# The time-mix stage of a four-layer block, in finer steps and in another order on every engine

### What is the reference?

```python
xa = _ln(x, ln1_w, ln1_b)
sx = concat([state[:, 1:2] - xa[:, :1], xa[:, :-1] - xa[:, 1:]], axis=1)
xxx = tanh((xa + sx * maa_x) @ maa_w1).reshape(b, l, 5, 32)
xxx = einsum('blfd,fde->blfe', xxx, maa_w2)
xm = xa[:, :, None] + sx[:, :, None] * (maa_stack + xxx)
xk, xw, xv, xr, xg = (xm[:, :, j] for j in range(5))
w = exp(-exp(time_decay + tanh(xw @ td_w1) @ td_w2))
r, k, v, g = xr @ Wr.T, xk @ Wk.T, xv @ Wv.T, silu(xg @ Wg.T)
def step(s, rkvw):                      # scan over the 64 tokens, 32 heads of 8
    a = k_t[..., :, None] * v_t[..., None, :]
    out = einsum('bhi,bhij->bhj', r_t, u * a + s)
    s = a + w_t[..., :, None] * s
    return s, out
og = group_norm(out) * gn_w + gn_b
x1 = x + og * g @ Wo.T
xc = _ln(x1, ln2_w, ln2_b)
sx2 = concat([state[:, 0:1] - xc[:, :1], xc[:, :-1] - xc[:, 1:]], axis=1)
rr = sigmoid((xc + sx2 * ffn_maa_r) @ Wfr.T)
kk = square(relu((xc + sx2 * ffn_maa_k) @ Wfk.T))
return x1 + rr * (kk @ Wfv.T)
```

### What does the change do?

The lists of steps of GpSimd, ScalarE, VectorE and TensorE in the time-mix stage are put in another order. Several steps are cut in two or more: the mixed streams into one step each on GpSimd and on VectorE, the products of the scan from pairs into single ones, `shift`, the group norm, the second layer norm's addition and statistics, and its two mixed inputs on VectorE, and the feed-forward's gate on ScalarE and TensorE. The instructions, their shapes and the SBUF and PSUM tiles stay the same; a few waits follow the new cuts. SyncE's list is as before.

```diff
--- before.py
+++ after.py
@@ -870,21 +870,15 @@
                 g.tensor_copy(xa[:, :, :, 0], edge[:, :, 1, bass.ds(NB * (i - 1), NB)]
                               ).then_inc(edge_ready, 1)
 
-            def mixed(i, f):
-                pool.wait_ge((k_ps, td1_ps, v_ps, r_ps, g_ps)[f], i)
-                pool.wait_ge(tf_ready, 2 * F * i + 2 * f + 2)
-                g.tensor_tensor(
-                    xm[f][:].rearrange("p c (b s) -> p c b s", s=S),
-                    tf[f][:].rearrange("p c (b s) -> p c b s", s=S), xa[:, :, :, 1:S1],
-                    ALU.add).then_inc(xm_ready, 1)
-
-            def mixed_early(i):
-                for f in range(3):
-                    mixed(i, f)
-
-            def mixed_late(i):
-                for f in range(3, F):
-                    mixed(i, f)
+            def mixed(f):
+                def step(i):
+                    pool.wait_ge((k_ps, td1_ps, v_ps, r_ps, g_ps)[f], i)
+                    pool.wait_ge(tf_ready, 2 * F * i + 2 * f + 2)
+                    g.tensor_tensor(
+                        xm[f][:].rearrange("p c (b s) -> p c b s", s=S),
+                        tf[f][:].rearrange("p c (b s) -> p c b s", s=S), xa[:, :, :, 1:S1],
+                        ALU.add).then_inc(xm_ready, 1)
+                return step
 
             def late_setup(i):
                 if first_trip(i):
@@ -925,6 +919,7 @@
                 reciprocal_deviation(ln2, ln2_s, i)
 
             def back_edge(i):
+                pool.wait_ge(xk2_ready, 2 * i)
                 pool.wait_ge(xr2_ready, 2 * i)
                 pool.wait_ge(sx2_ready, i)
                 g.nop(nofuse=True)
@@ -949,11 +945,12 @@
                     g.sem_inc(next_cleared, 1)
 
             pr.staggered(pool, [
-                (0, back_edge), (2, front_edge), (1, read_out(0)), (1, read_out(1)),
-                (1, read_out(2)), (0, gate), (1, read_out(3)), (2, late_setup), (2, mixed_early),
-                (2, mixed_late), (0, back_norm), (0, back_shift),
-                (3, front_norm), (1, read_out(4)), (1, read_out(5)), (1, read_out(6)),
-                (2, initial), (1, read_out(7)), (0, final), (1, clear_following)])
+                (3, clear_following), (2, front_edge), (1, read_out(0)), (1, read_out(1)),
+                (1, read_out(2)), (0, gate), (0, back_edge), (2, mixed(0)), (2, mixed(1)),
+                (2, mixed(2)), (2, mixed(3)), (2, late_setup), (0, back_norm),
+                (1, read_out(3)), (1, read_out(4)), (0, back_shift), (3, front_norm),
+                (1, read_out(5)), (1, read_out(6)), (2, initial), (1, read_out(7)),
+                (2, mixed(4)), (0, final)])
 
         @block.scalar
         def _(act_e):
@@ -1079,6 +1076,8 @@
                 act_e.wait_ge(rk_ready, i + 1)
                 act_e.wait_ge(fv_ps, i)
                 s.activation(kk[:], rk[:], ACT.Square).then_inc(kk_ready, 1)
+
+            def ffn_gate(i):
                 act_e.wait_ge(fr_ps, i + 1)
                 act_e.wait_ge(mo_ready, i)
                 s.activation(tr[:], bank(PS, 3, [NP, D]), ACT.Tanh, scale=0.5
@@ -1086,9 +1085,9 @@
 
             pr.staggered(act_e, [
                 (1, decay), (0, gathered), (2, front_turned), (0, square), (0, deviation),
-                (1, late_setup), (1, receptance), (2, shift_tanh), (0, group_norm),
-                (2, decay_in), (1, gate), (0, back_normalise), (2, decay_out),
-                (0, back_turned), (2, key), (3, front_normalise), (0, ffn_in), (2, value)])
+                (1, receptance), (2, shift_tanh), (0, group_norm), (0, back_normalise),
+                (2, decay_in), (0, back_turned), (2, decay_out), (0, ffn_in), (1, gate),
+                (2, key), (2, value), (0, ffn_gate), (3, front_normalise), (1, late_setup)])
 
         @block.vector
         def _(dve):
@@ -1126,6 +1125,8 @@
                 dve.wait_ge(tf_ready, 2 * F * i)
                 v.tensor_tensor(sx[:], xa[:, :, :, 0:S], xa[:, :, :, 1:S1], ALU.subtract
                                 ).then_inc(sx_ready, 1)
+
+            def shifted_in(i):
                 dve.wait_ge(sx_ready, i + 1)
                 dve.wait_ge(w1_ps, i)
                 for c in range(DC):
@@ -1134,29 +1135,27 @@
                         scalar=pr.col(f"{L}maa_x", c), in1=xa[:, c, :, 1:S1],
                         op0=ALU.mult, op1=ALU.add).then_inc(xx_ready, 1)
 
-            def mix(f0, f1):
-                def step(i):
-                    for f in range(f0, f1):
-                        dve.wait_ge(w2_ps, F * i + f + 1)
-                        dve.wait_ge(xm_ready, F * (i - 1) + f + 1)
-                        for c in range(DC):
-                            v.scalar_tensor_tensor(
-                                out=tf[f][:, c, :],
-                                in0=bank(PS, (6, 7, 4, 5, 6)[f], [DC, T])[:, c, :],
-                                scalar=pr.col(f"{L}maa_stack", 2 * f + c),
-                                in1=sx[:, c, :, :].rearrange("p b s -> p (b s)"),
-                                op0=ALU.add, op1=ALU.mult).then_inc(tf_ready, 1)
-                return step
-
-            def products(j0):
+            def mix(f):
+                def step(i):
+                    dve.wait_ge(w2_ps, F * i + f + 1)
+                    dve.wait_ge(xm_ready, F * (i - 1) + f + 1)
+                    for c in range(DC):
+                        v.scalar_tensor_tensor(
+                            out=tf[f][:, c, :],
+                            in0=bank(PS, (6, 7, 4, 5, 6)[f], [DC, T])[:, c, :],
+                            scalar=pr.col(f"{L}maa_stack", 2 * f + c),
+                            in1=sx[:, c, :, :].rearrange("p b s -> p (b s)"),
+                            op0=ALU.add, op1=ALU.mult).then_inc(tf_ready, 1)
+                return step
+
+            def product(j):
                 def step(i):
                     dve.wait_ge(k_ready, i + 1)
-                    dve.wait_ge(vrep_ps, HS // 2 * i + j0 // 2 + 1)
-                    dve.wait_ge(scan_done, HS * (i - 1) + j0 + 2)
-                    for j in range(j0, j0 + 2):
-                        v.tensor_tensor(
-                            a[:, j, :, :, 1:S1], kT[:].rearrange("p c (b s) -> p c b s", s=S),
-                            bank(PS, j % 2, [DC, NB, S]), ALU.mult).then_inc(a_ready, 1)
+                    dve.wait_ge(vrep_ps, HS // 2 * i + j // 2 + 1)
+                    dve.wait_ge(scan_done, HS * (i - 1) + j + 1)
+                    v.tensor_tensor(
+                        a[:, j, :, :, 1:S1], kT[:].rearrange("p c (b s) -> p c b s", s=S),
+                        bank(PS, j % 2, [DC, NB, S]), ALU.mult).then_inc(a_ready, 1)
                 return step
 
             def scan(j):
@@ -1198,7 +1197,10 @@
 
             def group_norm(i):
                 dve.wait_ge(sd_ready, i + 1)
+                dve.wait_ge(cn_ready, i)
                 v.reciprocal(rstd[:], sd[:]).then_inc(rstd_ready, 1)
+
+            def normalised(i):
                 dve.wait_ge(rstd_ready, i + 1)
                 dve.wait_ge(gn_ready, 2 * i)
                 v.tensor_tensor(cn[:], bank(PS, 3, [2, T]),
@@ -1211,19 +1213,25 @@
                 dve.wait_ge(out_ready, i)
                 v.tensor_tensor(x1[:], bank(PS, 3, [NP, D]), x_res[:], ALU.add
                                 ).then_inc(x1_ready, 1)
+
+            def back_statistics(i):
                 dve.wait_ge(x1_ready, i + 1)
                 dve.wait_ge(ln2_s.xn_ready, NP * i)
                 statistics(ln2, ln2_s, x1, i)
 
-            def back_shift(i):
-                dve.wait_ge(sx2_ready, i + 1)
-                dve.wait_ge(fr_ps, i)
-                for dst, name, done in ((xk2, "ffn_maa_k", xk2_ready), (xr2, "ffn_maa_r", xr2_ready)):
+            def back_mix(dst, name, done, free):
+                def step(i):
+                    dve.wait_ge(sx2_ready, i + 1)
+                    dve.wait_ge(free, i)
                     for c in range(DC):
                         v.scalar_tensor_tensor(
                             out=dst[:, c, :].rearrange("p (b s) -> p b s", s=S),
                             in0=sx2[:, c, :, :], scalar=pr.col(f"{L}{name}", c),
                             in1=xc[:, c, :, 1:S1], op0=ALU.mult, op1=ALU.add).then_inc(done, 1)
+                return step
+
+            back_key = back_mix(xk2, "ffn_maa_k", xk2_ready, fk_ps)
+            back_receptance = back_mix(xr2, "ffn_maa_r", xr2_ready, fr_ps)
 
             def ffn_out(i):
                 dve.wait_ge(tr_ready, i + 1)
@@ -1233,11 +1241,14 @@
                                        op0=ALU.add, op1=ALU.mult).then_inc(mo_ready, 1)
 
             pr.staggered(dve, [
-                (1, products(0)), (1, scan(0)), (1, scan(1)), (2, shift), (1, products(2)),
-                (1, bonus_out), (1, scan(2)), (0, group_norm), (1, scan(3)), (2, mix(0, 3)),
-                (2, mix(3, 5)), (0, back_norm), (1, products(4)), (3, front_norm),
```

(18 more changed lines are left out.)

### What did one profiled run look like?

One profiled execution on the slowest core, in us unless ns is written; L12 is line 12 of the kernel. 1 busy time (PEld: TensorE's weight loads), 2 busy tenths in 40 slices (PEclk: granted clock), 3 DMA queues, 4 the chain that ended last, 5 costly groups with the idle time before them and its releaser, 6 DMA issues. The chain is left out here.

```text
span 3877.4 us, 79378 instructions
## 1 busy us (share of the span) xinstructions
PE 3516.3 (91%) x30112; PEld 3064.4 (79%) x30112; DVE 2436.2 (63%) x4217; ACT 1458.2 (38%) x2693; POOL 1242.0 (32%) x1155
## 2 busy tenths in 40 slices
PE   5888878888886799999999999999999998999996
PEld 4777755555554699999999989999899997777775
DVE  4666647787784555556555555555555553888886
ACT  2333322433332343344433444433434432444442
POOL 1222226556653222222222222222222221333333
PEclk8999989999998899999999999999999998999998
DMA  2111110000000201121111211111211112111110
GB/s 81 32 32 35 33 54 14 22 19 16 22 16 27 71 33 32 43 65 55 33 32 37 70 45 44 32 32 60 60 44 32 32 35 62 32 43 41 30 46 18
DMA packets 174262, 151.76 MB, mean 39 GB/s; under 512 B 51712, under 2 KB 169312, under 8 KB 174048
## 3 DMA queue, kind: packets, MB, share of 16 engines
q1 hardware_dynamic: 169376, 144.49, 12.4%
q10 hardware_dynamic: 4800, 6.10, 0.5%
HBM read 121.19 MB, written 29.36 MB: 39 GB/s over the span
## 5 line engine op out<-in xcount | busy, mean ns | idle before, releaser
L1883 DVE TENSOR_TENSOR x_oT_lo<-psum,x_oT_hi 128x512 fp32r<-128x512 f32 x256 | 177.1, 692 | 259.1 <-ACT x_oT_hi L1752 259.1
L1746 ACT COPY x_pT<-psum 64x256 f32<-64x256 f32 x256 | 93.9, 367 | 621.3 <-PE psum L1989 616.6
L1674 POOL TENSOR_TENSOR x_pn<-x_sc,x_rs 128x512 f32<-128x512 f32 x128 | 134.3, 1049 | 577.2 <-DVE x_rs L1857 577.2
L1731 ACT ACTIVATE x_qT<-psum,x_bq_scaled 128x256 f32<-128x256 f32 x512 | 214.7, 471 | 161.5 <-PE psum L1911 161.5
L160 PE MATMUL psum<-l_wproj,l_act 128*128 128x256 f32 x1024 | 229.6, 382 | 29.7 <-ACT l_act L409 14.9
L1723 ACT ACTIVATE x_kT<-psum,cols 128x256 f32<-128x256 f32 x512 | 214.7, 470 | 107.9 <-PE psum L1911 106.4
L160 PEld LDWEIGHTS psum<-l_wproj,l_act 128*128 128x128 f32 x1024 | 191.9, 190 | 67.4 <-ACT l_act L2220 21.3
L2003 PE MATMUL psum<-x_pT,x_v 128*128 128x128 f32 x2048 | 238.9, 275 | 1.7 <-DVE x_pT L1876 1.7
L2003 PEld LDWEIGHTS psum<-x_pT,x_v 128*128 128x128 f32 x2048 | 234.2, 192 | 2.1 <-issue 1.9
L1842 DVE TENSOR_REDUCE x_mx<-psum 128x8 f32<-128x520 f32 x128 | 88.9, 694 | 233.3 <-PE psum L1968 233.3
L912 POOL TENSOR_TENSOR l_m<-l_rT,l_st 128x512 f32<-128x512 f32 x128 | 191.4, 1510 | 133.0 <-issue 78.9
(11 more groups left out here) (268 smaller groups left out, 9024.8 us busy)
## 6 DMA issues: line engine op xcount, KB each, us to landing
x_ctxT<-in_ctxT SPq DMA_DIRECT2D x64, 256.0 KB, 2.7
scratch<-l_outt SPq DMA_DIRECT2D x32, 256.0 KB, 2.2
l_x_in<-scratch SPq DMA_DIRECT2D x32, 256.0 KB, 2.7
l_x_res<-scratch SPq DMA_DIRECT2D x32, 256.0 KB, 3.0
x_x_in<-scratch SPq DMA_DIRECT2D x32, 256.0 KB, 2.9
cross_part<-x_outt SPq DMA_DIRECT2D x32, 256.0 KB, 2.5
x_x_res<-cross_part SPq DMA_DIRECT2D x32, 256.0 KB, 3.3
x_x_in<-cross_mid SPq DMA_DIRECT2D x32, 256.0 KB, 3.0
```

The costliest lines, as they stand in the source:

```text
L1674: nc.gpsimd.tensor_tensor(pn[t][:], sc[t][:, :, 0:S], rs[:, t, :].unsqueeze(2).to_broadcast([P, H, S]), ALU.mult).then_inc(p_ready, 1)
L1731: nc.scalar.activation(qT[:, h, :], bank(PS, 4 + h // 2, [2, T])[:, h % 2, :], ACT.Identity, bias=bq_scaled[:, hs, h:h + 1], scale=SCALE). ...
L1746: nc.scalar.copy(dst, src).then_inc(pT_ready[1], 1)
L1883: nc.vector.tensor_tensor(oT[1][part], bank(PS, (5, 6, 7, 0)[n], [4, P]), oT[0][part].bitcast(F32), ALU.subtract).then_inc(o_lo, 1)
```

### What were the times without the change?

| | kernel before |
|---|---|
| time, median of 3 | 3883.37 us |
| time of the profiled execution | 3879.32 us |
| its span | 3877.4 us |
| PE busy | 3516.3 us (91%) |
| DVE busy | 2436.2 us (63%) |
| ACT busy | 1458.2 us (38%) |
| POOL busy | 1242.0 us (32%) |

### What was predicted before the run?

TensorE's in-order queue and the trip's chain in bank 3 bound it; 3.0 us a trip removed, 0.3 given back, 40 us over 15 periods: 3883 to 3843, plus 4 for ScalarE: 3847 us, range 3826 to 3874.

### Faster or slower?

| | before | after |
|---|---|---|
| time, median | 3885.7 us | 3832.21 us |
| profiled execution's span | 3877.4 us | 3827.7 us |
| last product of a trip, first to sixteenth | 655.3 to 1260.1 us | 655.1 to 1214.5 us |

What follows compares the result with a forecast made beforehand.

Steps and rivals of the forecast that it cites:

- The term for the wait ahead of the output projection: On TensorE: mix_last, put into the 2.57 us wait for yT, removes about 1.1 us a trip.
- The terms for three more waits: On TensorE: filling the waits for rk, tr and td_t removes 0.78, 0.69 and 0.47 us a trip.
- What was given back: On VectorE: front_turn's copy holds it with less work ahead, costing about 0.3 us a trip.
- The size of a trip: Time-mix stage: a settled trip takes 39.3 us before the change; the new period is about 36.6 us.
- The allowance for ScalarE: 4 us off the total gain: key's copy waits for the late product(7), with value and tr behind it.

### Why the total came near, and what the sum had wrong

The forecast was 3847 us (3826 to 3874), 0.87 for faster; measured were 3832.21 us against 3885.7. It held that TensorE's in-order queue and the chain in bank 3 bound the trip, and that the change moves ready work into TensorE's waits without adding any. Both traces bear that out: over the 15 periods of the stage, from the first trip's last product to the sixteenth's, the kernel became 45.4 us shorter, and TensorE's idle time in them fell by 41.9 us (103.7 to 61.8), its busy time by 3.4. That the sum came within 15 us is in part luck: it took each filled wait for independent of the others, which the runs show to be wrong.

**The main cause.** The time of a trip is that of one loop through four engines: from the last feed-forward product over the next trip's group norm, x1, and the second norm's mixed input back to the last product. The new lists shorten three of its stretches by 1.39, 2.11 and 1.67 us and lengthen the fourth by 1.61, together 3.56 us in a settled trip (40.97 to 37.41 us); TensorE's idle time in it falls from 5.78 to 2.69 us. The periods as a whole gained 3.03 us on average, since two trips of the changed kernel took 38.84 and 39.06 us at a lower clock and the trips at the stage's ends gained less. The gain belongs to the lists together. TensorE's new list alone made the kernel before 64 us slower, all new lists but TensorE's 57 us slower, TensorE's and ScalarE's together 27 us slower. In the changed kernel, putting TensorE's fifth mix back behind the output projection cost 34 us, one scan back ahead of VectorE's mixes 24 us, the old order of the feed-forward's tail 45 us: 103 us in sum for a change that gained 53. Much of these losses is not idle time but the same matmuls at half clock for longer: in the six runs other than TensorE's list alone, TensorE's idle time over the stage grew by 3 to 20 us and its busy time by 18 to 50 us. So they show that the lists depend on each other, and not what each one's order is worth by itself. VectorE's and GpSimd's new lists were not run apart.

**The term for the wait ahead of the output projection** (for its input yT; the fifth mix's product was moved into it, "about 1.1 us") was too small. The 2.58 us of idle ahead of the projection are all gone, and 1.03 us ahead of the third spread of v (spread(4)) came in their place: 1.55 us. The difference is VectorE's: the scan product that frees spread(4)'s bank and the first mixes now come directly behind the group norm, where a scan (1.87 us in the trip at 776.6 us) had stood in front of them.

**The terms for three more waits** are all at zero in the changed kernel's trace: 0.78 us for rk, the relu with which ScalarE empties bank 3 ahead of the feed-forward's second product, 0.69 us for tr, the tanh that does so ahead of the last one, and 0.47 us for td_t, the decay's tanh. The step that failed in them was that they are independent and could be read from TensorE's gaps alone. In the kernel before, the same order of the tail (the value product between the feed-forward's first two, spread(0) ahead of the last) filled the gaps for rk and tr as well and cost 44 us: the value product had covered the wait for the second norm's mixed input (1.42 us of idle with it moved away), and the wait for yT grew by 0.9 us. That is 0.86 us more of idle time a trip, about 12 us in all; the other 30 us or so are busy time, as the half clock lasted longer. In the changed kernel the same order is worth just these two gaps in idle time (2.69 us a trip, 4.15 with the old order) and somewhat more than that in clock, 45 us together. There the path to the mixed input is shorter (9.58 instead of 11.25 us), so the value product has no wait to cover. The path from a trip's last product to the group norm needs both: it takes 11.83 us in the kernel before, 11.84 with the new tail alone, 11.70 with the new lists and the old tail, and 10.44 with all.

**What was given back** was set at 0.3 us, for the turn of the first norm, whose copy on ScalarE holds VectorE. That wait is 0.48 us, before 0.29. It stands in VectorE's path to the group norm and to the product for which TensorE waits, but can delay them by 0.2 us at most: without it the product at 774.11 us would have waited for the matmuls of its spread v, which end at 773.93 us. Besides it, 0.39 us came back at the turn of the second norm, which the sum did not have. With these the idle time adds up: 1.55 + 0.78 + 0.69 + 0.47 - 0.39 = 3.10, against 3.09 measured.

**The size of a trip.** The forecast called 39.3 us a settled trip. It was the first one, the only one at full clock; the next eleven took 40.96 us. It did no harm to the sum, since the projection ran at half clock in the usual trip of both kernels (3.52 and 3.57 us, against 1.99 at full clock).

**The allowance for ScalarE** (4 us taken off, for key's copy behind the late scan product) wasn't needed: vT, the copied value, was there when spread(0) came up, and tr when the last feed-forward product did. Without it the forecast gain was 40 us: 2.7 us a trip, where the 15 periods gained 3.03 on average. A settled trip's larger gain comes from the yT term and from 0.47 us of TensorE's busy time (35.19 to 34.72 us at the same 192 matmuls), for which the forecast had nothing. Of that, 0.40 us lies in the value product and the three of the feed-forward (7.61 us busy before, 7.21 after): with the gaps filled, one follows the other 1.73 to 1.83 us from start to start, where each is 1.89 to 1.99 us long by itself. Of the 53 us between the medians, those beyond the stage's 45.4 are not the change's as far as the traces show.

### What carries over to other kernels?

In software-pipelined lists on several in-order engines, follow one loop from a trip's end to the next and price a reordering by the stretches of that loop, each with the wait that ends last in it. The gap that a moved step fills on one engine says little, as it may have covered another wait where it stood. The parts of such a reordering are to be judged together: the feed-forward's tail, worth 45 us among the other new lists, cost 44 us alone. Look at several trips before calling one settled, and at the granted clock of each.

### What did the runs show of the hardware?

TensorE's clock fell to its half level (1.2 of 2.4 GHz) in nearly every trip of before and after, behind the gaps for the tanh and for what follows it. It fell as well where these were 1.15 and 1.03 us as where they were 1.15 and 2.58 us: shortening the gap won its own time and left the clock as it was. In the usual trips of these two kernels it also stayed low equally long (a mean of 0.96 over 40.97 us, and of 0.95 over 37.41). In the other orders of the lists it mostly stayed low longer. In two-microsecond windows of after the granted clock, the third number from the end of a row, reads

```profile
780.40:782.40 2.00, 2.00 (x13) 1.43 (x12) 2.00 (x6) 0.27 (x1) 1.66 (x3) 0.89 0.00 0
782.40:784.40 2.00, 2.00 (x5) 1.62 (x6) 2.00 (x6) 0.00 (x0) 2.00 (x3) 0.50 0.00 0
784.40:786.40 2.00, 2.00 (x8) 1.65 (x7) 0.71 (x2) 0.00 (x0) 2.00 (x3) 0.75 0.00 0
```

and in the kernel before with only the tail's new order it is at 0.50 from 854 to 863 us, over the output projection, the fifth mix's product and the gate product, although TensorE was busy without a gap in that time. A trip's mean clock was 0.95 in most trips of the changed kernel and 0.82 to 0.92 in most trips of the variants. What it costs shows where one kernel has trips with and without it: the kernel before took 39.32 us at full clock and 40.97 at 0.96, with 5.77 and 5.78 us of idle time; with the fifth mix's product put back behind the projection, the one trip without a low clock took 37.49 us and the usual one 40.8. What decides between a short and a long stretch at half clock was not isolated.

GpSimd's tiny operations got much longer when a scan ran on VectorE at the same time. Before, the three of the second norm (2 elements a partition) took 0.23, 0.72 and 0.20 us, while VectorE ran its products of k with the spread v, which take one input from PSUM; after, with scan(3) and scan(4) moved directly behind the statistics, the first two took 1.23 and 1.67 us:

```profile
788.10 2.37 DVE L1168 TENSOR_TENSOR_SCAN l_st<-l_w,l_a 128x520 f32<-128x520 f32 x2
```

```profile
788.14 1.23 POOL L855 TENSOR_SCALAR l_ln_minus<-l_ln_mv 128x2 f32<-128x2 f32 x1 [1.46 <-DVE l_ln_ve L1115]
789.33 1.67 POOL L119 TENSOR_TENSOR l_ln_rstd<-l_ln_ve,neg_half 128x2 f32<-128x2 f32 x1
791.14 0.20 POOL L860 TENSOR_TENSOR l_ln_shift<-l_ln_minus,l_ln_rstd 128x2 f32<-128x2 f32 x1
```

The two scans end at 790.47 us; the first small operation covers about half of them, the second ends 0.5 us behind them, and the third, under no scan, is as short as ever. That put about 2 us into the path to x1n, of which 0.39 reached TensorE. The Trainium skill (SBUF — State Buffer, "Who interferes with whom") states that a VectorE instruction with two SBUF inputs contends with a GpSimd instruction that reads SBUF, since its second input comes through the read interface that the two share. The scan has two SBUF inputs, and these lengths agree with that.
